# One-hot tiles by source, split between VectorE and ScalarE

**Profiler page.** The page is one execution under the profiler, slowest core; times in us unless marked ns, Lnnn a source line. Parts: engine busy times, 40 slices in busy tenths (PEclk is TensorE's granted clock), DMA queues, the critical chain, the costliest instruction groups (busy, mean ns, idle before and its releaser), DMA issues. The chain is left out here.

```text
span 11166.5 us, 222476 instructions
## 1 busy us (share of the span) xinstructions
PE 6493.5 (58%) x78380; PEld 5291.2 (47%) x78380; DVE 5509.9 (49%) x9822; ACT 2441.2 (22%) x5238; POOL 7064.5 (63%) x7464
## 2 busy tenths in 40 slices
PE   3444444311888866666665666666666666666677
PEld 1222222211788755545455554554555544455677
DVE  5444444489666634444443444444434444443766
ACT  1111111100555511111111111111111111111444
POOL 5777777700455567777774777777747777776444
PEclk7566666555999878888886888888868888888888
DMA  1000000078666511111110111111101111111565
GB/s 45 9 10 9 9 9 9 9 272 305 239 233 233 204 19 21 21 21 21 21 21 16 21 21 21 21 21 21 21 16 21 21 21 21 21 21 18 189 212 201
DMA packets 476234, 745.37 MB, mean 67 GB/s; under 512 B 217956, under 2 KB 392341, under 8 KB 468758
## 3 DMA queue, kind: packets, MB, share of 16 engines
q1 hardware_dynamic: 269290, 660.96, 17.9%
q0 software_dynamic: 206848, 83.15, 5.2%
HBM read 628.95 MB, written 114.66 MB: 67 GB/s over the span
## 5 line engine op out<-in xcount | busy, mean ns | idle before, releaser
L1409 POOL DMA_INDIRECT arena<-node_table,index_slots x4848 | 4581.2, 945 | 1867.7 <-issue 1444.5
L1463 PE MATMUL ps<-arena 128*128 128x256 f32 x9696 | 2933.2, 469 | 1843.5 <-DVE arena L1543 1839.6
L1463 PEld LDWEIGHTS ps<-arena 128*128 128x128 f32 x9696 | 2276.5, 241 | 2431.2 <-issue 1990.8
L534 POOL DMA_INDIRECT records_by_block<-arena x1616 | 1549.5, 959 | 661.2 <-issue 591.8
L920 POOL TENSOR_TENSOR arena<-arena 128x416 f32<-128x416 f32 x980 | 928.0, 947 | 1486.4 <-ACT arena L1016 1485.9
L1531 DVE TENSOR_TENSOR arena<-dst_in_window,ps 128x128 f32<-128x128 f32 x606 | 173.9, 287 | 2586.0 <-PE ps L1463 2586.0
L1536 DVE TENSOR_TENSOR arena<-arena,ps 128x2048 f32<-128x2048 f32 x606 | 1386.4, 2288 | 76.9 <-DVE arena L1531 20.9
L1486 ACT ACTIVATE arena<-ps 128x512 f32<-128x512 f32 x606 | 627.2, 1035 | 2874.5 <-PE ps L1463 2874.5
L979 PE MATMUL ps<-x_parts,arena 128*128 128x32 bf16 x36015 | 1051.5, 176 | 205.9 <-DVE x_parts L1066 179.2
L1470 PE MATMUL ps<-arena 128*32 128x96 f32 x9696 | 855.3, 247 | 496.3 <-ACT arena L1488 496.3
L979 PEld LDWEIGHTS ps<-x_parts,arena 128*128 128x128 fp8e4 x36015 | 987.9, 96 | 230.3 <-issue 227.7
(11 more groups left out here) (215 smaller groups left out, 5259.2 us busy)
## 6 DMA issues: line engine op xcount, KB each, us to landing
arena<-onehot_of_dst SPq DMA_DIRECT2D x245, 800.0 KB, 6.3
arena<-onehot_of_src SPq DMA_DIRECT2D x245, 800.0 KB, 4.4
arena<-dst_lane_rows SPq DMA_DIRECT2D x49, 1600.0 KB, 8.8
arena<-node_table,index_slots POOLq DMA_INDIRECT x4848, 2.4
arena<-basis_factors SPq DMA_DIRECT2D x606, 80.0 KB, 1.9
onehot_of_dst<-arena SPq DMA_DIRECT2D x49, 800.0 KB
onehot_of_src<-arena SPq DMA_DIRECT2D x49, 800.0 KB
records_by_block<-arena POOLq DMA_INDIRECT x1616, 2.1
```

Source lines behind the costliest of these rows:

```text
L534: nc.gpsimd.indirect_dma_start(mem.records, bass.IndirectOffsetOnAxis(q.place[:, slot, j:j + 1], 0), q.slot[:, slot, j, :], None).then_inc ...
L1409: nc.gpsimd.indirect_dma_start(stage[:, slot, j, :], None, table, bass.IndirectOffsetOnAxis(mem.index[:, slot, j:j + 1], 0)).then_inc(s[f" ...
L1463: last = nc.tensor.matmul(out, left[:, slot, j, :, :].rearrange("p k c -> p (k c)"), right[:, slot, j, :, :].rearrange("p w k -> p (w k)") ...
```

**Old kernel.**

| what | before |
|---|---|
| time, median of 3 runs | 11157.05 us (11154.34 to 11159.97) |
| the profiled execution: its own time, its span | 11168.32 us, 11166.5 us |
| busy: TensorE, VectorE, ScalarE, GpSimd | 6493.5, 5509.9, 2441.2, 7064.5 us |
| the loop of `one_hots`, first to last compare by source | 2289.0 to 2804.1 us, 49 times |
| mean granted TensorE clock over the span | 0.781 |

**Reference program.**

```python
def _L0_gnn_ref(emb, edge_weight, row, col, num_layers):
    w = edge_weight[:, None]
    X = emb
    for _ in range(num_layers):
        msgs = w * X[col]
        X = jax.ops.segment_sum(msgs, row, num_segments=n)
    return X
...
edge_index = jnp.stack([src, dst])
x = _layernorm(x + _L0_gnn_ref(x, edge_weight, src, dst, 3), axis=-1)
```

**Modification.** In each chunk VectorE compares the first 38 tiles of `to_node` and no longer all 50. For the last 12, ScalarE computes the absolute difference of the row 0..127 and the slot's number, one pass for each tile into a new bf16 buffer `far`, and then in one pass over all 12 tiles the value 1 less that difference, floored at zero, as fp8. A new semaphore `made_last` has to be reached, besides `made_node`, before the store of `to_node` and before TensorE's sums.

```diff
--- before.py
+++ after.py
@@ -749,9 +749,11 @@
     rows = to_edge_flat.bitcast(BF16)[:, 0:NB * P]
     to_node = room(2 * TC * P, FP8).rearrange("p (a n) -> p a n", a=2)
     lane_of = record.rearrange("p (b t) f -> p b t f", b=NB)
+    BY_DVE = 38
+    far = room((TC - BY_DVE) * P, BF16)
 
     with semaphores(nc, "onehots", "loaded chain turned copied rows_stored made_edge made_node summed taken "
-                                   "lanes0 lanes1 stored0 stored1 sums_turned sums_copied "
+                                   "lanes0 lanes1 stored0 stored1 made_last far_made act_passed sums_turned sums_copied "
                                    "sums_stored lane_copied dve_passed pe_passed sp_passed") as s:
         with nc.Block() as block:
             @block.sync
@@ -773,6 +775,7 @@
                     sp.dma_start(mem.to_edge[bass.ds(b, 1), :, :].rearrange("b p n -> p (b n)"),
                                  to_edge[:, slot, :].bitcast(BF16)).then_inc(s[f"stored{slot}"], 16)
                     sp.wait_ge(s["made_node"], b + 1)
+                    sp.wait_ge(s["made_last"], b + 1)
                     sp.sem_inc(s["sp_passed"], 1)
                     sp.dma_start(mem.to_node[bass.ds(b, 1), :, :].rearrange("b p n -> p (b n)"),
                                  to_node[:, slot, :].bitcast(BF16)).then_inc(s[f"stored{slot}"], 16)
@@ -810,6 +813,7 @@
 
                 def total(slot, b):
                     pe.wait_ge(s["made_node"], b + 1)
+                    pe.wait_ge(s["made_last"], b + 1)
                     pe.wait_ge(s["taken"], b + 1)
                     pe.sem_inc(s["pe_passed"], 1)
                     for t in range(TC):
@@ -833,6 +837,28 @@
                     cols = BANK if n < 12 else P
                     nc.scalar.activation(rows[0:TC, n * BANK:n * BANK + cols], mem.ps[0:TC, n % 4, 0:cols],
                                          ACT.Copy).then_inc(s["copied"], 1)
+
+                def make_last(slot, b):
+                    act.wait_ge(s["lane_copied"], b + 1)
+                    if not isinstance(b, int) or b:
+                        act.wait_ge(s["made_last"], b)
+                    act.sem_inc(s["act_passed"], 1)
+                    for t in range(BY_DVE, TC):
+                        at = (t - BY_DVE) * P
+                        last = nc.scalar.activation(far[:, at:at + P], mem.iota_b[:, :], ACT.Abs,
+                                                    bias=lane[:, slot, t:t + 1], scale=-1.0)
+                    last.then_inc(s["far_made"], 1)
+                    act.wait_ge(s["far_made"], b + 1)
+                    act.sem_inc(s["act_passed"], 1)
+                    nc.scalar.activation(to_node[:, slot, BY_DVE * P:], far, ACT.Relu, bias=mem.ones[:, 0:1], saturate=False,
+                                         scale=-1.0).then_inc(s["made_last"], 1)
+
+                make_last(0, 0)
+                make_last(1, 1)
+                with act.Fori(1, (NB - 1) // 2) as i:
+                    make_last(0, 2 * i)
+                    make_last(1, 2 * i + 1)
+                make_last(0, NB - 1)
 
             @block.vector
             def _(dve):
@@ -858,9 +884,9 @@
                     dve.sem_inc(s["dve_passed"], 1)
                     v.tensor_scalar(to_edge[:, slot, :], lanes[:, slot, :], mem.lane[:, 0:1], None,
                                     ALU.is_equal, saturate=False).then_inc(s["made_edge"], 1)
-                    v.tensor_tensor(to_node[:, slot, :].rearrange("p (t e) -> p t e", e=P),
-                                    mem.iota_b[:, :].unsqueeze(1).to_broadcast([P, TC, P]),
-                                    bcast(lane[:, slot, :], P), ALU.is_equal,
+                    v.tensor_tensor(to_node[:, slot, 0:BY_DVE * P].rearrange("p (t e) -> p t e", e=P),
+                                    mem.iota_b[:, :].unsqueeze(1).to_broadcast([P, BY_DVE, P]),
+                                    bcast(lane[:, slot, 0:BY_DVE], P), ALU.is_equal,
                                     saturate=False).then_inc(s["made_node"], 1)
 
                 def take(slot, b):
```

**Forecast.** The prediction took DMA transfers to bound the changed loop at 9.9 us a chunk, above VectorE's 9.08; saving 48 x 0.82 = 39 us gives 11157 - 39 = 11118 us, 8 times in 10 between 11080 and 11146.

**After the run.** Change in run time: -0.45%.

| what | after | beside before |
|---|---|---|
| time, median of 5 runs | 11112.01 us (11100.21 to 11113.97) | 11157.05 us |
| ratio to before, 95% interval | 0.9955 (0.9942 to 0.9969) | |
| the profiled execution: its own time, its span | 11112.01 us, 11110.3 us | 11168.32 us, 11166.5 us |
| loop of `one_hots`, first to last compare by source | 2287.1 to 2751.2 us, 464.1 us | 515.1 us |
| one chunk of it (a 48th) | 9.67 us | 10.73 us |

The kernel is 45 us faster, 0.45%. The loop alone is 51.0 us shorter in the traces.

The account below looks back on a forecast made before the run.

Parts of the forecast that it names:

- VectorE binds the loop: In the one-hot loop before the change, VectorE is busy 497 of 504 us, 10.72 us a chunk, nearly all two compares.
- 38 tiles take 5.18 us, so VectorE needs 9.08 us a chunk: In the loop's compare by source, 38/50 of 6.82 us is 5.18 us, leaving VectorE 9.08 us of work a chunk.
- ScalarE needs 5.0 us and stays off the path: In each chunk, twelve passes of 0.29 us plus one of 1.47 us, ready before VectorE's own share.
- The saving is about half of what the compare gives up: Over the loop, 48 x 0.82 = 39 us saved, against 48 x 1.64 = 79 us by VectorE alone.
- the transfers are a second limit close behind: In the loop, each chunk moves 3.28 MB at a DMA share of 0.90, holding a chunk at about 9.9 us.
- the busy time is 0.90 x 10.72 = 9.65 us: DMA busy time per chunk of the loop, claimed to exceed VectorE's new 9.08 us; at burst share 0.97, 9.95 us.
- Between bursts the share drops to 0.72: In the loop before the change, the DMA share was said to be 0.72 between bursts, against 0.97 in them.
- The strongest way to no gain: In the loop, a load queued behind two stores lands late, cycle above 10.3 us, kernel about 11145 us; within 0.2%: 0.23.
- VectorE would wait for the load of the lane rows: In the loop after the change, VectorE waits on this load, with a chunk taking 9.9 us.

**Why the prediction was right, and where its mechanism was not.**

The kernel was forecast at 11118 us and took 11112.01, down from 11157.05; the forecast saving of 39 us measured 45. The main cause is that VectorE's compare by source fell from 6.82 to 5.22 us in a loop in which VectorE alone bound. With ScalarE's part left out the loop still took 466.6 us, against 464.1 with it and 515.1 before, so the shorter compare makes the gain and ScalarE's work costs nothing. Point by point:

- VectorE binds the loop, said of the kernel before: right. There it waited for nothing but its own copies. Issuing the load early in the kernel before left the time alone (11160.32 us beside 11159.16).
- 38 tiles take 5.18 us, so VectorE needs 9.08 us a chunk: right within 0.05 us. The compare took 5.22 us, and where VectorE didn't wait (load issued early, 38 tiles) a chunk took 9.13 us.
- ScalarE needs 5.0 us and stays off the path: right. Its twelve passes take 3.61 us together, the pass of 1536 columns 1.57 us, 5.2 us a chunk. The trace has 387 ns for one pass, but they start 0.29 us apart ((3.61 - 0.39)/11), as the estimate had it. The Trainium skill ("ScalarE: Activation LUTs", section "What ACT_TABLE_LOAD costs") gives 280 ns and 0.833 ns a column for a pass whose bias is one number for each partition, read from a tensor, and an overlap of about 93 ns between passes. This trace agrees: 280 + 128 x 0.833 = 387 ns for one, and 12 x 387 - 11 x 93 = 3621 ns for the twelve.
- The saving is about half of what the compare gives up, since the transfers are a second limit close behind: the loss is real, its size and its kind were off. The compare's 1.60 us became 1.06 us a chunk, 51.0 us in the loop, where 0.82 us and 39 us were forecast.
- The step that failed: "the busy time is 0.90 x 10.72 = 9.65 us", read as work that a chunk's transfers need, and raised to 9.9 us. It was no such need. With the load alone issued earlier in the kernel before, the same 305 GB/s came at a share of 0.80. On top of the change that move gave 359 GB/s, 9.13 us a chunk and 11080.25 us. With 32 tiles on VectorE as well the loop reached 366 GB/s, share 0.99, 8.95 us a chunk and 11072.11 us, well below the 9.65. The Trainium skill ("Perfetto Trace Analysis", section "Identifying the Most-Contended Engine") says to judge DMA by HBM utilization and not by occupancy, which it calls misleading with 16 engines. These runs agree on the occupancy, with 0.90 and 0.80 at one rate.
- "Between bursts the share drops to 0.72", taken as the rest between transfers: a misreading beside it. That stretch still held the end of the transfers, at 299 GB/s. The gap came right behind it, between the end of VectorE's compare and the next load. In it the DMA engines of the kernel before moved nothing, as all that had been issued earlier had landed:

```profile
2542.70:2543.30 0.60, 0.55 (x21) 0.58 (x22) 0.44 (x3) 0.00 (x0) 0.00 (x0) 0.50 0.00 0
```

- What held the loop at 9.67 us instead: the order of the issues. A slot's load goes out only after that slot's compare by source, lands about 9.9 us later, and then the two compares (8.7 us) must run before the next. With 0.7 us from the compare's end to the issue, that turn is 0.7 + 9.9 + 8.7 = 19.3 us for two chunks, 9.65 us each. With 6 more tiles moved to ScalarE and the order kept, the chunk fell to 9.16 us and the kernel to 11083.04 us, which a limit of rate at 9.67 us would have forbidden. The same sum fits there: 0.7 + 9.6 + 7.9 = 18.2 us, 9.1 us a chunk.
- The strongest way to no gain is that the load, issued after the store, lands late and holds the cycle above 10.3 us: the mechanism named there was the one that acted, but it held the cycle at 9.67 us. That VectorE would wait for the load of the lane rows, as the forecast had it, came true for this reason. The load's time from issue to landing grew from 8.8 to 9.9 us, and by an estimate the whole loss hangs on that growth: with a landing after 8.8 us the turn would be 0.7 + 8.8 + 8.7 = 18.2 us, 9.1 us a chunk, which is VectorE's own need.

So that the time came out within 6 us of the forecast is in part luck: two different limits lie close together, 9.9 us estimated from the share and 9.67 us measured from the turn.

What makes a load of 1600 KB land in 9.9 us and not in 8.8 wasn't isolated. The traces point to earlier transfers that are still under way when it is issued. In the kernel before there were hardly any: the window above is the stretch ahead of one load, and in the 0.6 us ahead of each of 47 loads the DMA share was 0.26 at most, with landings 8.6 to 9.6 us after the issue. In the kernel after it differs from chunk to chunk. Of the windows below, the first is followed by a load issued at 2535.68, on which VectorE could start 10.3 us later, the second by one issued at 2555.36, with 9.0 us:

```profile
2535.00:2535.60 0.60, 0.47 (x18) 0.50 (x19) 0.28 (x3) 0.18 (x1) 0.00 (x0) 0.50 0.99 416
...
2554.60:2555.30 0.70, 0.49 (x19) 0.52 (x20) 0.54 (x5) 0.20 (x1) 0.00 (x0) 0.50 0.35 146
```

Not every load follows this: some that were issued after a quiet stretch took over 10 us too, as the one issued at 2728.13 with 10.5 us. No run here kept the turn and took the overlap away, so this cause is not shown.

**What to carry to other kernels.**

Where a double-buffered load is issued only after the last step of the chunk, add up the whole turn (issue to landing, every step until the next issue) and divide it by the buffers: that is a limit of its own, beside the busiest engine and beside the bandwidth. A busy share of the DMA engines close to 1 doesn't show that limit or the bandwidth's; the rate in GB/s and what the waits end on do. When work is moved off a binding engine, look at once at what each load waits for before it is issued: here moving one issue up was worth 26 us in the loop on top of the change (464.1 to 438.4 us), and nothing without it. Count in the turn the landing time of the loaded state: the 8.8 us of the kernel before would by that sum have hidden this limit; the 9.9 us of the kernel after made it.

**What the runs showed of the hardware.**

- The busy share of the DMA engines is not a measure of work. In the kernel before, the same 305 GB/s over 404 us stood at 0.90 with the load issued behind both stores, and at 0.80 with the load between them.
- A mix of broadcast loads and stores, half of the bytes each, reached 366 GB/s over 404 us on this core at a share of 0.99 (32 tiles on VectorE, load issued early); before the change a burst of 9 us had shown 324 GB/s at 0.97.
- In the same variant ScalarE's 341 us of work in a 404 us window, beside VectorE's 373, left VectorE's compare by destination at 3553 ns, to the nanosecond that of the kernel before.
